# The identity made on VectorE instead of through DRAM, and idle products of one kind, in a two-layer attention and expert kernel

## The chip, the cores and the metric

The kernel runs on one core of one Trainium2 chip. The metric is device time in microseconds (us) of one execution, the median of several. Five engines work side by side and wait for one another on semaphores: TensorE (PE; PEld is its weight load), VectorE (DVE), ScalarE (ACT), GpSimd (POOL) and SyncE (SP), which here only issues DMA transfers. In the names of rows SPq, ACTq and POOLq are these engines' own issuing of DMAs. TensorE has two clock levels, 1.2 and 2.4 GHz; a granted clock of 1.00 in a table means the upper one, 0.50 the lower.

## The reference

x has 1024 rows of 128 numbers, the context 6404 rows of 128. Four blocks follow one another, each added to x:

```
x = x + L0_xattn(layernorm(x), ctx, ctx, mask, ...)   # 16 heads of depth 8, softmax over 6404 keys
x = x + L0_ffn(layernorm(x), ...)                     # 31 gelu experts, top 3 by softmax, one shared; + its own input
x = x + L1_xattn(layernorm(x), ctx, w_sim, b_sim, W_qv, b_qv)   # co-attention in both directions, then one product of 4 x 128 features
x = x + L1_ffn(layernorm(x), ...)                     # silu-gated shared expert and the best one of 32 by argmax
```

All is in float32; scores are computed from bfloat16 parts that add up to the float32 numbers.

## The kernel before, in words

Every engine has one program, written out by hand in order; there is no scheduler. What one engine writes for another is guarded by a semaphore that the writer raises and the reader waits for. The order of work on an engine is the order of the lines in its program.

**Preparation (0 to about 90 us).** x is loaded as 128 partitions of 8 rows. The context is loaded in four pieces of key tiles (`CONTEXT_PIECES`: tiles 0 to 3, 4 to 15, 16 to 31, 32 to 49) and a tail of 4 rows. TensorE turns each group of four tiles (`turn_ctx`, L633 to L643) by transposes against the identity `ident`; ScalarE copies the result to `c_T` (L1119); TensorE multiplies it with the key weights (`keys`, L645 to L651); ScalarE and VectorE split the keys in three bfloat16 parts (L1121 to L1133, L1372 to L1384); SyncE spreads these over the rows of `kbuf` by DMA (L356 to L373). In between stand the mask, which needs two transposes (L703, L704) and a chain of small VectorE operations (L1355 to L1362), and the layer norm of x (L1325 to L1341), whose result is turned (L706) and becomes the queries. From the fourth group on, maxima of scores are taken (`max_pair` on TensorE, `maxima` on VectorE), which the softmax needs ahead of its exponentials.

The identity comes to TensorE in three steps. VectorE clears 129 columns of `turned` and sets the first to 1 (L1350, L1351). SyncE stores these 128x129 numbers as one run in DRAM (L333); read again in rows of 128, the ones lie on the diagonal. SyncE waits for the store (L339) and loads them into `ident` (L340). In SyncE's queue context piece 0 is issued between the store and the load, and the mask and the other pieces behind the load. TensorE waits for the identity before anything else (L614).

**Attention of the first layer (to about 1263 us).** 32 passes, one for each head and half of the queries. In each pass 51 key tiles: TensorE computes scores (L748), ScalarE takes exponentials (L1192), TensorE weighs the values with them (L755), and VectorE takes the maxima of a later pass (L1392) from further score products (L669).

**Projection and feed-forward entry (about 1263 to 1290 us).** The heads' sums are normalised, turned (L816) and multiplied with the output weights (L819). VectorE adds the residual (L1445) and makes the next layer norm; meanwhile TensorE has nothing to compute and runs idle products, whose results nobody reads: `keep_warm_tiled` (L621 to L631) and four of `keep_warm` (L617 to L619). `keep_warm(bank, n)` multiplies the identity with itself n times in float32; each appears in the trace as two instructions. `keep_warm_tiled` runs 38 bfloat16 products of 512 columns on the parts of the queries, on strips of 64 or 14 rows at row positions 0, 32, 64 and 96. Then the normalised x is turned (L827), the router's logits are computed (L831), the first hidden products of the experts follow (L838), seven more idle products (L862) and the outputs (L866). VectorE makes the gates from the logits (L1454 to L1473) with exponentials by ScalarE (L1219), and adds each expert's output times its gate (L1485). Behind the feed-forward layer stands another layer norm, and beside it `keep_warm(4, 27)` (L894).

**Second layer (1400 us to the end).** Co-attention with the same turned context, then the sorted experts.

The names: `c_nat` (context as loaded) lies in `kbufs`, so the trace calls the context's load kbufs<-in_ctx_dram. `turned` is a buffer that is used again later in the kernel.

Of the kernel before, what the change touches and what calls it, by code (L numbers as in the profile page):

```python
# [14 lines left out]
F32 = mybir.dt.float32  # L15
BF16 = mybir.dt.bfloat16
ALU = mybir.AluOpType
# [3 lines left out]
P = 128  # L21
BANK = 512
# [14 lines left out]
STRIP = 32  # L37
# [90 lines left out]
def build_program(nc, x, ctx_in, mask, wq, bq, wk, bk, wv, bv, wo, bo, ws1, bs1, ws2, bs2, we1, be1, we2, be2,  # L128
                  wr, br, w_sim, b_sim, w_qv, b_qv, gate_w, sh_gate, sh_up, sh_down, rt_gate, rt_up, rt_down, out):
    ctx = ExitStack()  # L130
    with ctx:
        def sb(name, shape, dt=F32):
            return ctx.enter_context(nc.sbuf_tensor(name, shape, dt))

        def sem(name):
            return ctx.enter_context(nc.semaphore(name))

        def dram(name, shape, dt):
            return nc.dram_tensor(name, shape, dt, kind="Internal").ap()
# [12 lines left out]


        mask_rows = dram("mask_rows", [6, KPAD], BF16)
        diagonal = dram("diagonal", [P * (P + 1)], F32)

# [4 lines left out]
        ident = sb("ident", [P, P])  # L163
# [4 lines left out]
        turned = sb("turned", [P, TOKENS])  # L168
# [4 lines left out]
        q_parts = sb("q_parts", [P, 3, TOKENS], BF16)  # L173
# [104 lines left out]
        ps = ctx.enter_context(nc.psum_tensor("ps", [P, 8, BANK], F32))  # L278
# [2 lines left out]

        names = """ident_done tail_zeroed mask_padded qones_ready slots_ready zeros_ready diag_ready diag_stored ones_ready values_ready sel_ready
        x_loaded wk_loaded wq_loaded w_loaded mask_loaded mask_turned mask_least maskparts_ready mr_stored
        ffn_w_loaded chain var_ready std_ready xn_ready turn_ready turn_copied ctxT_ready ctxT_copied k_ready
        k_read k_rest k_mid q_ready kparts_ready qparts_ready res_ready max_ready max_free neg_ready
# [8 lines left out]
        S = {n: sem(n) for n in names}  # L296
# [32 lines left out]
        @block.sync  # L329
        def _(sp):  # L330
            sp.dma_start(x_nat[:, :, :], x[0].rearrange("(p t) d -> p t d", t=TT)).then_inc(S["x_loaded"], 16)
            sp.wait_ge(S["diag_ready"], 1)
            sp.dma_start(diagonal.rearrange("(p n) -> p n", n=P + 1), turned[:, 0:P + 1]).then_inc(S["diag_stored"], 16)  # L333

            def load_context(a, b, done):
                sp.dma_start(c_nat[:, a:b, :], context_rows[:, a:b, :]).then_inc(done, 16)

            load_context(*CONTEXT_PIECES[0], ctx_loaded[0])
            sp.wait_ge(S["diag_stored"], 16)  # L339
            sp.dma_start(ident[:, :], diagonal[0:P * P].rearrange("(p n) -> p n", n=P)).then_inc(S["ident_done"], 16)  # L340
            m = mask[0, 0, 0, :]
            sp.wait_ge(S["mask_padded"], 1)
            sp.dma_start(maskp[:, 0:FULL], m[0:FULL * P].rearrange("(p t) -> p t", t=FULL)).then_inc(S["mask_loaded"], 16)
# [267 lines left out]

        @block.tensor
        def _(pe):
            pe.wait_ge(S["ident_done"], 16)  # L614


            def keep_warm(bank, n):  # L617
                for _ in range(n):
                    pe.matmul(ps[:, bank, 0:P], ident[:, :], ident[:, :], start=True, stop=True)  # L619

            def keep_warm_tiled():  # L621
                a, b = q_parts[:, 0, :], q_parts[:, 1, :]
                for i in range(6):
                    pe.matmul(ps[:, 4 + i % 2, :], a[i % 2 * 64:i % 2 * 64 + 64, 0:P], b[i % 2 * 64:i % 2 * 64 + 64, 0:BANK], start=True, stop=True)
                for i in range(8):
                    pe.matmul(ps[:, 4 + i % 4, :], a[i % 4 * 32:i % 4 * 32 + 14, 0:P], b[i % 4 * 32:i % 4 * 32 + 14, 0:BANK], start=True, stop=True)
                for j in range(3):
                    for i in range(4):
                        pe.matmul(ps[:, 4 + i, :], a[i % 2 * 64:i % 2 * 64 + 64, 0:P], b[i % 2 * 64:i % 2 * 64 + 64, 0:BANK], start=True, stop=False)
                    for i in range(4):  # L630
                        pe.matmul(ps[:, 4 + i, :], a[i * 32:i * 32 + 14, 0:P], b[i * 32:i * 32 + 14, 0:BANK], start=False, stop=True)  # L631

            def turn_ctx(s):  # L633
                if s >= 2:
# [182 lines left out]
            for t in range(TT):  # L817
                wait_turned(pe, 2, t)
                last = pe.matmul(ps[:, 2 + t // 4, (t % 4) * P:(t % 4 + 1) * P], turned[:, t * P:(t + 1) * P], w_o[:, :],  # L819
                                 start=True, stop=True)  # L820
            last.then_inc(S["attn_ready"], 1)


            keep_warm_tiled()
            keep_warm(7, 4)
            pe.wait_ge(S["xn_ready"], 2)
            turn(pe, xn, 0)  # L827
            pe.wait_ge(S["ffn_w_loaded"], 16 * 11)
            for t in range(TT):
                wait_turned(pe, 3, t)  # L830
                last = pe.matmul(ps[:, 4, t * 32:t * 32 + experts0], xnT[:, t * P:(t + 1) * P], w_r[:, :],  # L831
                                 start=True, stop=True)
# [64 lines left out]
            for t in range(TT):  # L897
                wait_turned(pe, 4, t)
                last = pe.matmul(ps[:, 5, 2 * t:2 * t + 1], xnT[:, t * P:(t + 1) * P], cols[:, 2:3], start=True, stop=True)
# [98 lines left out]
            for t in range(TT):  # L998
# [3 lines left out]
                last = pe.transpose(ps[:, 6 + t // 4, (t % 4) * P:(t % 4 + 1) * P], xn[:, t, :], ident[:, :])  # L1002
                if t % 4 == 3:
                    last.then_inc(S["turn_ready"], 1)
            for t in range(TT):
                wait_turned(pe, 5, t)
                last = pe.matmul(ps[:, 4 + t // 4, (t % 4) * 32:(t % 4 + 1) * 32], xnT[:, t * P:(t + 1) * P], w_gate1[:, :],
                                 start=True, stop=True)
# [305 lines left out]
        def _(dve):  # L1314
            links = [0]

            def link(ins):

                links[0] += 1
                ins.then_inc(S["chain"], 1)  # L1320
                dve.wait_ge(S["chain"], links[0])
# [25 lines left out]
                link(dve.tensor_copy(mid, rest))  # L1347
                return dve.tensor_tensor(lo, rest, mid, ALU.subtract)

            link(dve.memset(turned[:, 0:P + 1], 0.0))  # L1350
            dve.memset(turned[:, 0:1], 1.0).then_inc(S["diag_ready"], 1)  # L1351
            dve.wait_ge(S["x_loaded"], 16)
            layernorm(x_nat)
            dve.wait_ge(S["mask_loaded"], 32)
# [17 lines left out]
            def rest_of_keys(s):  # L1372
                w = key_tiles_of(s) * P
                dve.wait_ge(S["k_read"], s + 1)
                if s >= 2:
                    dve.wait_ge(S["kparts_ready"], s - 1)
                dve.tensor_tensor(probs[:, 2 + s % 2, 0:w], probs[:, s % 2, 0:w], k_parts[:, s * BANK:s * BANK + w], ALU.subtract)\
                   .then_inc(S["k_rest"], 1)
# [27 lines left out]
            for s in range(3, STEPS + 2):  # L1406
                if s <= STEPS:
                    rest_of_keys(s - 1)
                if s >= 4:
                    split_keys(s - 2)  # L1410
                if s >= LAG:
                    maxima(s - LAG, 0)
                    maxima(s - LAG, 1)
                if s == 5:
                    dve.wait_ge(S["ident_done"], 16)
                    dve.tensor_reduce(sel[:, :], ident[:, :].rearrange("p (g d) -> p d g", d=STRIP), AX.X, ALU.add)\
                       .then_inc(S["sel_ready"], 1)
            for m in range(STEPS + 2 - LAG, MAX_STEPS):
# [47 lines left out]
            for t in range(TT):  # L1466
                last = dve.max(top8[:, t, :], lg[:, t, 0:E])
            link(last)
            link(dve.tensor_copy(sel8[:, :, 0:3], top8[:, :, 0:3]))
            for t in range(TT):  # L1470
                last = dve.match_replace(lg2[:, t, 0:E + 5], sel8[:, t, :], lg[:, t, 0:E + 5], 0.0)
# [171 lines left out]
            for half in range(2):  # L1643
# [3 lines left out]
                for t in range(4 * half, 4 * half + 4):  # L1647
                    last = dve.max(top8[:, t, :], lg[:, t, 0:E1])
# [3 lines left out]
                for t in range(4 * half, 4 * half + 4):  # L1652
                    last = dve.match_replace(lg2[:, t, 0:E1 + 7], sel8[:, t, :], lg[:, t, 0:E1 + 7], 3e38)
# [113 lines left out]
```

## Time and profile before

| what | time |
| --- | --- |
| median of 3 runs | 1760.74 us (1758.61 to 1761.64) |
| the profiled execution | 1760.29 us |
| its span, first to last instruction | 1758.5 us |
| TensorE busy | 1692.8 us, 96% |
| VectorE busy | 1292.1 us, 73% |
| ScalarE busy | 1125.6 us, 64% |
| mean granted clock of TensorE | 0.989 |

The span is the time between the first and the last instruction; the execution's time has 1.8 us around it. Times in rows are from the start of the span. A busy share is an average over stages with different limits: in the attention TensorE is busy all the time, in the first 90 us and around the layer norms it waits. Durations of matmul instructions are modelled and overlap, so a run of many is read from its start and its total.

### The profile page before, as it was taken

What the parts mean: (1) busy time and instruction counts of PE and PEld (TensorE: products, weight loads), DVE (VectorE), ACT (ScalarE), POOL (GpSimd) and SP (SyncE); (2) the same over time, 40 slices, a digit from 0 to 9 for tenths busy, and PEclk for the clock granted to TensorE, in tenths of its full rate; (3) what the DMA queues carried; (4) which work ended last, traced back from release to release, by engine and by line L of the source; (5) the groups of instructions that cost most, each with busy time, mean ns of one, the idle gap of its engine ahead of it and who ended that gap; (6) DMA issues with size and microseconds to landing.
All of it is one profiled execution on the core that took longest, in us unless ns stands there. A gap on an engine that the chain in (4) does not pass through costs nothing.

```text
span 1758.5 us, 27795 instructions
## 1 busy us (share of the span) xinstructions
PE 1692.8 (96%) x9954; PEld 719.6 (41%) x9955; DVE 1292.1 (73%) x1823; ACT 1125.6 (64%) x2255; POOL 115.8 (7%) x345
## 2 busy tenths in 40 slices
PE   5799999999999999999999999999999999999796
PEld 3532222222222222222222222332377767777686
DVE  6878888888888888888888888777266666666733
ACT  4467777777777777777777777667743355555332
POOL 0000001000010000000000000000000000000055
PEclk9999999999999999999999999999999999999999
DMA  3141120211202112021120211000211410000433
GB/s 112 31 49 19 23 30 11 34 18 22 30 12 34 14 18 26 4 27 14 18 26 5 27 14 18 4 3 1 88 25 40 124 51 1 1 1 20 126 117 100
DMA packets 57916, 58.93 MB, mean 34 GB/s; under 512 B 14153, under 2 KB 52761, under 8 KB 56169
## 3 DMA queue, kind: packets, MB, share of 16 engines
q1 hardware_dynamic: 53875, 51.10, 15.4%
q0 software_dynamic: 2752, 5.67, 1.0%
q8 instruction: 79, 1.29, 0.3%
q10 hardware_dynamic: 1152, 0.39, 0.2%
q14 instruction: 58, 0.48, 0.1%
HBM read 31.24 MB, written 6.33 MB: 21 GB/s over the span
## 4 chain that ended last, share of the span: by engine, by line
PE 88%; DVE 4%; ACT 3%; DMA 2%; issue 2%; SPq 0%; POOL 0%; POOLq 0%; ACTq 0%; DVEq 0%
PE ps L755 23%; PE ps L748 22%; PE ps L669 19%; PE ps L928 5%; PE ps L909 5%; PE ps L838 3%; PE ps L866 3%; PE ps L917 2%; DMA k_parts<-xs_sorted 1%; PE ps L1066 1%; ACT probs L1192 1%; DVE step_max L1392 1%; PE ps L685 1%; DMA kbufs<-in_ctx_dram 0%; PE ps L777 0%
## 5 line engine op out<-in xcount | busy, mean ns | idle before, releaser
L1392 DVE TENSOR_REDUCE step_max<-ps 128x2 f32<-128x1024 f32 (+1 forms) x832 | 963.3, 1200 | 210.1 <-PE ps L669 210.1
L1192 ACT ACTIVATE probs<-ps 128x512 f32<-128x512 f32 x1632 | 842.3, 604 | 281.8 <-PE ps L748 281.7
L748 PE MATMUL ps<-qbufs,kbufs 78*128 78x512 bf16 x1632 | 498.5, 382 | 3.3 <-ACT probs L1192 1.4
L669 PE MATMUL ps<-kbufs,qbufs 75*128 75x512 bf16 (+1 forms) x1664 | 490.5, 376 | 10.4 <-DVE step_max L1392 6.2
L755 PE MATMUL ps<-probs,v 128*9 128x512 f32 x3264 | 435.2, 595 | 0.0
L748 PEld LDWEIGHTS ps<-qbufs,kbufs 78*128 78x128 bf16 x1632 | 123.9, 96 | 533.3 <-ACT probs L1192 426.0
L669 PEld LDWEIGHTS ps<-kbufs,qbufs 75*128 75x128 bf16 x1664 | 162.0, 98 | 164.2 <-DVE step_max L1392 7.4
L1600 DVE COPY probs<-ps 128x512 f32<-128x512 f32 (+1 forms) x104 | 69.8, 671 | 86.0 <-PE ps L917 85.8
L755 PEld LDWEIGHTS ps<-probs,v 128*9 128x9 f32 x3264 | 49.4, 88 | 168.1 <-ACT probs L1192 143.5
L1249 ACT COPY k_parts<-ps 128x512 f32<-128x512 f32 (+1 forms) x104 | 59.2, 570 | 83.1 <-PE ps L909 82.9
L928 PE MATMUL ps<-kbufs,probs 128*128 128x128 f32 (+1 forms) x816 | 109.0, 277 | 0.1
L909 PE MATMUL ps<-c_T,ew 128*128 128x512 f32 (+1 forms) x208 | 102.4, 583 | 0.6 <-ACT k_parts L1249 0.6
L1485 DVE SCALAR_TENSOR_TENSOR res<-ps,gates,res 128x128 f32<-128x128 f32 x256 | 71.9, 344 | 40.2 <-PE ps L866 40.1
L928 PEld LDWEIGHTS ps<-kbufs,probs 128*128 128x128 f32 (+1 forms) x816 | 99.8, 191 | 1.5 <-DVE probs L1600 0.3
L1232 ACT ACTIVATE probs<-ps,b1s 128x512 f32<-128x512 f32 x64 | 43.9, 687 | 68.4 <-PE ps L838 68.4
L1261 ACT ACTIVATE probs<-k_parts,nmax 128x512 f32<-128x512 f32 (+1 forms) x104 | 73.6, 708 | 16.4 <-DVE nmax L1520 9.4
L866 PEld LDWEIGHTS ps<-kbufs,probs 128*128 128x128 f32 x512 | 67.1, 191 | 29.7 <-issue 29.6
L526 POOL CAST shift_part<-neg_max 128x4 bf16<-128x4 f32 x32 | 5.9, 185 | 1092.9 <-PE ps L748 605.3
L1515 DVE TENSOR_REDUCE chunk_max<-k_parts 128x1 f32<-128x512 f32 (+1 forms) x104 | 68.1, 656 | 4.5 <-ACT k_parts L1249 4.5
L917 PEld LDWEIGHTS ps<-ident,probs 128*128 128x128 f32 (+1 forms) x408 | 49.6, 140 | 50.1 <-issue 25.7
L866 PE MATMUL ps<-kbufs,probs 128*128 128x128 f32 x512 | 67.5, 275 | 0.0
L838 PE MATMUL ps<-xnT,kbufs 128*128 128x512 f32 x128 | 67.3, 610 | 0.0
(275 smaller groups left out, 901.6 us busy)
## 6 DMA issues: line engine op xcount, KB each, us to landing
kbufs<-k_parts SPq DMA_DIRECT2D x45, 306.0 KB
kbufs<-in_L_ffn_We_dram SPq DMA_DIRECT2D x62, 64.0 KB, 1.9
xs_sorted<-zeros POOLq DMA_DIRECT2D x39, 64.5 KB, 2.0
k_parts<-xs_sorted SPq DMA_DIRECT2D x9, 258.0 KB, 3.0
kbufs<-in_ctx_dram SPq DMA_DIRECT2D x2, 1152.0 KB
qbufs<-q_parts SPq DMA_DIRECT2D x96, 24.0 KB
kbufs<-in_ctx_dram SPq DMA_DIRECT2D x2, 1024.0 KB, 9.8
v<-L_ffn_routed_gate_w_dram SPq DMA_DIRECT2D x16, 128.0 KB, 2.5
```

The lines of the kernel that those rows point to most:

```text
L669: last = pe.matmul(ps[:, 3 + t, 0:w], qbuf[n % 3][0:ROW_SHIFT, t * P:(t + 1) * P], kbuf[h % 3][0:ROW_SHIFT, s * BANK:s * BANK + w], start= ...
L748: pe.matmul(ps[:, bank_of(place), :], kbuf[(n // 2) % 3][0:ROWS, t * P:(t + 1) * P], qbuf[n % 3][0:ROWS, :], start=True, stop=True).then_i ...
L755: pe.matmul(ps[j * STRIP:j * STRIP + DV, 7, :], v9[:, t, n // 2, :], probs[:, (KT * n + t) % SLOTS, :], start=(t < 4), stop=(t >= KT - 4), ...
L838: pe.matmul(ps[:, half, :], w1s[:, slot, :], xnT[:, half * HALF:(half + 1) * HALF], start=True, stop=True)\
L866: last = pe.matmul(ps[:, 2 + half, t * P:(t + 1) * P], hid[half][:, t * P:(t + 1) * P], w2s[:, slot, :], start=True, stop=True)
L909: pe.matmul(ps[:, c % 2, 0:width(c)], ew[:, :], c_T[:, c * BANK:c * BANK + width(c)], start=True, stop=True)\
L917: last = pe.transpose(ps[0:w, 2 + c % 2, k * P:(k + 1) * P], probs[:, c % 2, k * P:k * P + w], ident[:, :])
L928: last = pe.matmul(ps[:, 4, 0:P], probs[0:w, 2 + c % 2, k * P:(k + 1) * P], c_nat[0:w, 4 * c + k, :], start=(c == 0 and k == 0), stop=(c = ...
L1192: act.activation(probs[:, u % SLOTS, :], ps[:, bank_of(place), :], ACT.Exp, scale=SCALE)\
L1261: act.activation(probs[:, c % 2, 0:w], sims[:, c * BANK:c * BANK + w], ACT.Exp, bias=nmax1[:, 0:1], accum_out=dens[:, c:c + 1]).then_inc(S ...
L1392: dve.tensor_reduce(step_max[:, n % 2, 2 * pair:2 * pair + 2, s], ps[:, 3 + 2 * pair:5 + 2 * pair, 0:w], AX.X, ALU.max)\
L1485: last = dve.scalar_tensor_tensor(out=res[:, tt, :], in0=ps[:, 2 + half, t * P:(t + 1) * P], scalar=gates[:, tt, 4 * i + k:4 * i + k + 1], ...
```

## The change

Three things are edited. The diagonal in DRAM, its store and its load are gone, with the semaphores `diag_ready` and `diag_stored`. VectorE makes the identity by itself: it clears `ident`, writes the number d into column d of a block of 128x32 (32 memsets), transposes that block in squares of 32x32, and compares the two in four squares on the diagonal: where column number and turned column number are equal, the result is 1. And `keep_warm_tiled` with the four products behind it becomes 27 of `keep_warm`.

```
 sync:
             sp.dma_start(x_nat[:, :, :], x[0].rearrange("(p t) d -> p t d", t=TT)).then_inc(S["x_loaded"], 16)
-            sp.wait_ge(S["diag_ready"], 1)
-            sp.dma_start(diagonal.rearrange("(p n) -> p n", n=P + 1), turned[:, 0:P + 1]).then_inc(S["diag_stored"], 16)
...
             load_context(*CONTEXT_PIECES[0], ctx_loaded[0])
-            sp.wait_ge(S["diag_stored"], 16)
-            sp.dma_start(ident[:, :], diagonal[0:P * P].rearrange("(p n) -> p n", n=P)).then_inc(S["ident_done"], 16)
 tensor:
-            pe.wait_ge(S["ident_done"], 16)
+            pe.wait_ge(S["ident_done"], 1)
...
-            keep_warm_tiled()
-            keep_warm(7, 4)
+            keep_warm(7, 27)
             pe.wait_ge(S["xn_ready"], 2)
 vector:
-            link(dve.memset(turned[:, 0:P + 1], 0.0))
-            dve.memset(turned[:, 0:1], 1.0).then_inc(S["diag_ready"], 1)
+            dve.memset(ident[:, :], 0.0)
+            number, other = turned[:, 0:STRIP], turned[:, STRIP:2 * STRIP]
+            for d in range(STRIP):
+                last = dve.memset(turned[:, d:d + 1], float(d))
+            link(last)
+            link(dve.transpose(other, number))
+            for i in range(0, P, STRIP):
+                last = dve.tensor_tensor(ident[i:i + STRIP, i:i + STRIP], number[i:i + STRIP, :], other[i:i + STRIP, :], ALU.is_equal)
+            last.then_inc(S["ident_done"], 1)
             dve.wait_ge(S["x_loaded"], 16)
```

SyncE's queue at the start of the program; kbufs<-in_ctx is the context (pieces 0 to 3 and the tail), line numbers of the changed kernel are its own. Before:

```order
L331 DMA x_nat<-in_x_dram 128x1024
L333 DMA diagonal<-turned 128x129 [waits diag_ready]
L336 DMA kbufs<-in_ctx_dram 128x512
L340 DMA ident<-diagonal 128x128 [waits diag_stored]
L343 DMA maskp<-in_mask_Bx1x1xS_fk_dram 128x50 [waits mask_padded]
L344 DMA maskp<-in_mask_Bx1x1xS_fk_dram 4x1
L336 DMA kbufs<-in_ctx_dram 128x1536
L336 DMA kbufs<-in_ctx_dram 128x2048
```

And now, the same stretch of SyncE's queue:

```order
L330 DMA x_nat<-in_x_dram 128x1024
L333 DMA kbufs<-in_ctx_dram 128x512
L338 DMA maskp<-in_mask_Bx1x1xS_fk_dram 128x50 [waits mask_padded]
L339 DMA maskp<-in_mask_Bx1x1xS_fk_dram 4x1
L333 DMA kbufs<-in_ctx_dram 128x1536
L333 DMA kbufs<-in_ctx_dram 128x2048
```

Context piece 0 takes the place of the store, and nothing stands between it and the mask: the pieces no longer wait behind the load of the identity.

TensorE between the output projection (L819, now L802) and the first expert outputs; the L603 rows (now L598) are the transposes of the normalised x, L831 (now L813) the router's logits. Before:

```order
L624 MATMUL ps<-q_parts 128x512 x6
L626 MATMUL ps<-q_parts 128x512 x8
L629 MATMUL ps<-q_parts 128x512 x4
L631 MATMUL ps<-q_parts 128x512 x4
L629 MATMUL ps<-q_parts 128x512 x4
L631 MATMUL ps<-q_parts 128x512 x4
L629 MATMUL ps<-q_parts 128x512 x4
L631 MATMUL ps<-q_parts 128x512 x4
L619 MATMUL ps<-ident 128x128 x4
L603 MATMUL ps<-ident,xn 128x128 [waits xn_ready]
```

And now:

```order
L802 MATMUL ps<-w_o,turned 128x128 [waits turn_copied]
L802 MATMUL ps<-w_o,turned 128x128 x3
L614 MATMUL ps<-ident 128x128 x27
L598 MATMUL ps<-ident,xn 128x128 [waits xn_ready]
L598 MATMUL ps<-ident,xn 128x128 x7
L813 MATMUL ps<-w_r,xnT 128x31 [waits turn_copied,ffn_w_loaded]
```

One run of 27 products on the identity stands where eight groups of strips and four such products stood; what waits, and for what, is the same.

## Rows read from the trace of the kernel before

**Rows 1.** The page, the chain that ended last: shares of the span by engine.

```profile
PE 88%; DVE 4%; ACT 3%; DMA 2%; issue 2%; SPq 0%; POOL 0%; POOLq 0%; ACTq 0%; DVEq 0%
```

**Rows 2.** Timeline, 0 to 14 us: start, duration, engine, line, output<-input, [idle before <-releaser].

```profile
1.27 0.44 SPq L333 DMA_DIRECT2D diagonal<-turned  x1
...
1.75 0.44 SPq L336 DMA_DIRECT2D kbufs<-in_ctx_dram  x1
...
4.80 1.65 DVE L1328 BATCH_NORM_STATS2 stats<-x_nat 128x6 f32<-128x128 f32 x8 [3.60 <-DMA x_nat<-in_x_dram]
5.53 0.33 SPq L340 DMA_DIRECT2D ident<-diagonal  x1
...
6.80 1.75 SPq L336 DMA_DIRECT2D kbufs<-in_ctx_dram  x3
```

**Rows 3.** Timeline, 12 to 48 us: TensorE's starts, idle products, one VectorE operation.

```profile
12.53 1.12 PE L642 MATMUL ps<-ident,kbufs 128*128 128x128 f32 x4 [12.53 <-DMA ident<-diagonal]
...
14.50 1.11 PE L642 MATMUL ps<-ident,kbufs 128*128 128x128 f32 x4 [0.85 <-DMA kbufs<-in_ctx_dram]
...
19.97 0.28 DVE L1346 TENSOR_TENSOR acc_sb<-acc_sb 51x128 f32<-51x128 f32 x1
...
37.92 1.49 PE L619 MATMUL ps<-ident 128*128 128x128 f32 x6
...
42.28 0.83 PE L619 MATMUL ps<-ident 128*128 128x128 f32 x6
```

**Rows 4.** Chain in order of time, 0 to 70 us: start, duration, what.

```profile
6.80 7.65 DMA kbufs<-in_ctx_dram
```

**Rows 5.** Timeline, 1255 to 1300 us: the feed-forward entry.

```profile
1268.47 0.82 PE L624 MATMUL ps<-q_parts 64*128 64x512 bf16 x6
...
1275.17 1.09 PE L603 MATMUL ps<-ident,xn 128*128 128x128 f32 x8 [1.66 <-DVE xn L1338]
...
1276.60 3.51 PE L831 MATMUL ps<-w_r,xnT 128*128 128x31 f32 x16 [0.33 <-ACT xnT L1107]
...
1279.91 3.75 PE L838 MATMUL ps<-xnT,kbufs 128*128 128x512 f32 x4
...
1283.33 1.27 ACT L1232 ACTIVATE probs<-ps,b1s 128x512 f32<-128x512 f32 x2
...
1285.06 1.06 PE L866 MATMUL ps<-kbufs,probs 128*128 128x128 f32 x8
...
1286.61 1.13 DVE L1485 SCALAR_TENSOR_TENSOR res<-ps,gates,res 128x128 f32<-128x128 f32 x4
...
1288.57 1.05 PE L866 MATMUL ps<-kbufs,probs 128*128 128x128 f32 x8
```

**Rows 6.** Windows: length, engines' busy time, granted clock, DMA share, GB/s.

```profile
1268.00:1272.00 4.00, 4.00 (x39) 1.22 (x38) 3.25 (x15) 0.22 (x1) 0.00 (x0) 1.00 0.25 66
...
1277.00:1280.00 3.00, 3.00 (x16) 3.00 (x15) 0.00 (x0) 1.24 (x1) 0.00 (x0) 0.50 0.02 5
...
1405.00:1409.00 4.00, 3.52 (x26) 3.05 (x27) 2.23 (x3) 1.07 (x2) 0.29 (x1) 1.00 0.76 224
```

**Rows 7.** Timeline, 1255 to 1300 us: two memsets that follow each other.

```profile
1275.19 0.07 DVE L1450 MEMSET lg<- 128x8 f32 x1
1275.21 0.07 DVE L1451 MEMSET sel<- 128x8 f32 x1
```

**Rows 8.** DMA queues, 6 to 9 us: packets, MB, share of 16 engines.

```profile
q10 hardware_dynamic: 210, 0.10, 69.9%
```

**Rows 9.** Windows: 12 to 14.5 us, columns as in rows 6.

```profile
12.00:14.50 2.50, 1.12 (x5) 0.72 (x5) 0.21 (x1) 0.59 (x1) 0.00 (x0) 1.00 1.02 430
```

**Rows 10.** Timeline, 1396 to 1425 us: idle products, transposes, narrow products.

```profile
1398.65 6.19 PE L619 MATMUL ps<-ident 128*128 128x128 f32 x54
...
1405.24 1.09 PE L603 MATMUL ps<-ident,xn 128*128 128x128 f32 x8 [0.41 <-DVE xn L1338]
...
1406.57 1.95 PE L899 MATMUL ps<-cols,xnT 128*128 128x1 f32 x16 [0.24 <-ACT xnT L1107]
```

More of the change, by code:

```diff
@@ L154, in build_program @@
         mask_rows = dram("mask_rows", [6, KPAD], BF16)
-        diagonal = dram("diagonal", [P * (P + 1)], F32)
         xs_sorted = dram("xs_sorted", [tiles1 * P, XROW], F32)
@@ L278, in build_program @@
         ps = ctx.enter_context(nc.psum_tensor("ps", [P, 8, BANK], F32))
-        names = """ident_done tail_zeroed mask_padded qones_ready slots_ready zeros_ready diag_ready diag_stored ones_ready values_ready sel_ready
+        names = """ident_done tail_zeroed mask_padded qones_ready slots_ready zeros_ready ones_ready values_ready sel_ready
         x_loaded wk_loaded wq_loaded w_loaded mask_loaded mask_turned mask_least maskparts_ready mr_stored
@@ L619, in keep_warm @@
                     pe.matmul(ps[:, bank, 0:P], ident[:, :], ident[:, :], start=True, stop=True)
[L621 to L631, printed above, removed]
             def turn_ctx(s):
@@ L1414, in _ @@
                 if s == 5:
-                    dve.wait_ge(S["ident_done"], 16)
+                    dve.wait_ge(S["ident_done"], 1)
                     dve.tensor_reduce(sel[:, :], ident[:, :].rearrange("p (g d) -> p d g", d=STRIP), AX.X, ALU.add)\
```

## The prediction, made before the changed kernel ran

> **What bounds the kernel now.** I read the page's chain first: TensorE carries 88% of the work that ended last [rows 1]. What the change touches lies at both ends of the attention, so a gain counts only where it moves the start of TensorE's dense work. Then the timeline of the first 14 us, SyncE's queue above all. SyncE stores a diagonal at 1.27, issues context piece 0 at 1.75, stands still until 5.53, loads the diagonal back as the identity, and only then issues the mask and, from 6.80, context pieces 1 to 3 [rows 2]. The identity lands at 12.53, TensorE's longest wait. Four transposes follow, and then TensorE waits again: the next four start at 14.50, for context piece 1 [rows 3]. The chain in order of time agrees: it runs through 7.65 us from the issue of the context pieces, not through the identity [rows 4]. So the first gain is measured by piece 1 (6.80 + 7.65 = 14.45), not by the 12.5 us wait.
>
> The second place is the entry of the feed-forward layer. From 1268.47 TensorE runs idle products, 38 on strips of the query parts and four on the identity, and then waits 1.66 us for the normalised rows at 1275.17 [rows 5]. Behind it the granted clock is 0.50 (that is 1.2 GHz; it was 1.00 from 1268 to 1272) [rows 6]. The 16 router products take 3.51 us, the first four hidden products 3.75, and the first output product starts at 1285.06 [rows 5].
>
> The profiled execution took 1760.29 us: span 1758.5 plus 1.8 around it; the median of the three runs is 1760.74, 0.45 above. The sum is made against 1760.29.
>
> **The change, part by part: preparation.** Removed: two memsets, and a store and a load through DRAM with SyncE's wait between them. Added on VectorE: a memset of the identity, 32 one-column memsets, one transpose in blocks, four comparisons of 32x32. Memsets that follow each other start 0.02 us apart and last 0.07 [rows 7]: 32 of them are 0.7 us, or 2.2 if each waited for the one ahead. The other six have no row of their own; the nearest are the 0.07 of a small memset and the 0.28 of a tensor_tensor of 51x128 [rows 3, 7]. I take 0.2 each, 1.2 in all, since the work is nearer in size to the second. VectorE is free from 1.2 at the latest (4.80 less its wait of 3.60 [rows 2]), so the identity stands at 3.1, between 2.3 and 5.1. That is hidden: VectorE waits for x until 4.80 anyway, so the layer norm is 0.3 us late at worst, and TensorE's first transposes need context piece 0 besides. If the cover were gone, nothing would be lost until the identity came within 1.1 us of piece 1, the time of the four transposes ahead of it [rows 3].
>
> SyncE's queue loses two issues and the wait. Issues stand 0.48 apart (1.27 and 1.75 [rows 2]): piece 0 takes the place of the store at 1.27, the two mask loads come at 1.75 and 2.2, piece 1 at 2.7 instead of 6.80. When does it land?
> - Nearest row: its own 7.65 us again [rows 4]. 2.7 + 7.65 = 10.35 against 14.45: gain 4.1.
> - Low end: from 6 to 9 us ScalarE's queue (q10) keeps the DMA engines 69.9% busy with 0.10 MB, and SyncE's queue has no packet there [rows 8]. If it is these slow packets that set the landing, piece 1 lands when it did: gain 0. Less than that isn't to be had from this transfer, as no queue gets more to do.
> - High end: pieces 0 and 1 (1 MB) moved at the 430 GB/s of 12 to 14.5 us [rows 9] from the landing of x at 4.80: 2.4 us, so 7.2, gain 7.2.
> I take the nearest row and add half of q10's 2.1 us (0.699 x 3), since piece 1 now moves while q10 is busy: 11.4, gain 3.1.
>
> What follows piece 1 keeps its distance: keys, mask chain, splits and maxima wait for one another, not for a clock time, and the mask stands ahead of piece 1 in SyncE's queue. TensorE runs at half rate there: four transposes take 1.12 us, where eight take 1.09 at 1275.17 [rows 3, 5]. It is at half again at 37.92, where six idle products take 1.49, and not at 42.28, where they take 0.83 [rows 3]. Such stretches may fall on other work once all is shifted; I count nothing for them in the sum and 1.5 us either way in the range, about two such differences.
>
> **Idle products of one kind.** 27 products on the identity replace the 42. The same 27 already stand behind the feed-forward layer: 54 instructions, 6.19 us [rows 10]. From 1268.47 they end at 1274.66, inside the 1275.17 at which the rows come: nothing is delayed, and the idle time shrinks from 1.66 to 0.5 us. What the clock does then is read at that other place: 54 instructions, 0.41 us idle, eight transposes, 16 narrow products in 1.95 us, and the clock stays at 1.00 [rows 6, 10]. If it does so here, the router products take 1.95 instead of 3.51, 1.56 less. Logits, exponentials and the first Gelu (half of the 1.27 from 1283.33, so done at 1284.0) follow them: 1282.4; hidden products and the 14 idle instructions behind them gain more than that. The first output product moves from 1285.06 to 1282.5. The third, at 1288.57, needs the first addition, which needs the gates and ended at 1286.61 + 1.13 = 1287.74: now 1286.2 [rows 5]. So 2.4 us remain of 2.5. Bounds: 0 if the clock falls as before, 2.4 if it holds, and less than nothing in the last rival. I take 2.4, as the place of [rows 10] is the nearest.
>
> Sum: 1760.29 - 3.1 - 2.4 = 1754.8.
>
> **Rivals.**
> 1. The clock falls at the feed-forward entry all the same: 1760.29 - 3.1 = 1757.2. For it: it fell there before, in a stretch that ends with the same transposes and router products. Against: the other place, put together alike, held [rows 6, 10]. The Trainium skill ("TensorE: Matmul & The Clock Gate", Part 4) says that transposes don't count as busy for the clock as other products do; by that the stretch that doesn't count would run from 1274.66 to the end of the transposes at about 1276.3, three times the 0.5 us of idleness, and the clock could fall there. The eight transposes at 1405.24 didn't cost the clock, so the trace so far doesn't bear it out.
> 2. The transfer is set by the other queue, and the early issue gains nothing: 1760.29 - 2.4 = 1757.9. For it: the slow 6 to 9 us. Against: SyncE's queue had nothing to send then, so the rows don't show it being held. Rivals 1 and 2 together leave 1760.3.
> 3. Slower: the idle products run too long. If the clock is already at half when they start, six take 0.66 more (1.49 for 0.83 [rows 3]), so 54 instructions take 5.9 more and end at 1280.6. From five or so at half rate on they overrun the 0.5 us of room and hold up the transposes; the whole price is 5.4. 1760.29 - 3.1 + 5.4 = 1762.6. Against: 1.00 from 1268 to 1272 [rows 6].
>
> **How the numbers follow.** Chances: forecast 0.50, rival 1 0.25, rival 2 0.12, both together 0.07, rival 3 0.06. About 0.2% (3.5 us, so 1757.2 against the median) is what a measurement of this kernel tells from no change. The forecast's own range is 1752.5 to 1757.0, the sum with the 1.5 us and part of the way to the ends of the landing, and nearly all of it is faster (0.48). Rival 1 stands on the bound and gives half (0.13), rival 2 0.05: faster 0.66. Same: the rest of these and the double case, 0.29. Slower 0.05. The range goes from 1752.5 to 1759.9: it holds rivals 1 and 2 with their scatter, and leaves out the slower case, half of the double one and the outer part of the high end.
>
> **What would show it.** Right: identity done before 5 us; piece 1 issued near 2.7, TensorE's second group of transposes at 10.5 to 12.5; 54 idle instructions that end about half a microsecond before the transposes; the clock at 1.00 through the router products, these in 2 us. Wrong: the second group of transposes at 14 or later with the identity long there; rows of 0.50 behind the router products; idle products of more than 6.5 us.

## The result, and the profile after

The changed kernel took 1755.54 us, the median of 7 runs (1754.16 to 1756.98), against 1760.79 us of the kernel before, also 7 runs (1758.61 to 1761.64): ratio 0.9973, 95% interval 0.9964 to 0.9983. The same kernel timed once more, below, gave 1756.76 us and 0.9981 (0.9972 to 0.9990). So it is faster by 0.2 to 0.3%, 3.5 to 5.3 us. The forecast was 1754.8. The profiled execution took 1755.83 us, its span 1753.8.

The timeline of the kernel after, 0 to 14 us (start, duration, engine, line, output<-input, idle before it and what ended that), answers [rows 2, 3]:

```profile
0.90 0.17 DVE L1333 MEMSET ident<- 128x128 f32 x1 [0.90 <-PEq L1745]
1.02 0.82 DVE L1336 MEMSET turned<- 128x1 f32 x32
1.26 0.44 SPq L333 DMA_DIRECT2D kbufs<-in_ctx_dram  x1
...
1.87 0.21 DVE L1338 STREAM_TRANSPOSE turned<-turned 128x32 f32<-128x32 f32 x1
2.12 0.77 DVE L1340 TENSOR_TENSOR ident<-turned 32x32 f32<-32x32 f32 x4
...
2.68 1.30 SPq L333 DMA_DIRECT2D kbufs<-in_ctx_dram  x3
...
4.78 1.64 DVE L1310 BATCH_NORM_STATS2 stats<-x_nat 128x6 f32<-128x128 f32 x8 [1.89 <-DMA x_nat<-in_x_dram]
...
7.13 1.09 PE L625 MATMUL ps<-ident,kbufs 128*128 128x128 f32 x4 [7.13 <-DMA kbufs<-in_ctx_dram]
...
9.53 1.12 PE L625 MATMUL ps<-ident,kbufs 128*128 128x128 f32 x4 [1.31 <-DMA kbufs<-in_ctx_dram]
```

The identity stands at 2.89 (2.12 + 0.77), nearly two microseconds ahead of x. TensorE's long wait is now for context piece 0 (7.13), and the second group of transposes starts at 9.53, where it started at 14.50. The chain in order of time goes through the same transfer as in [rows 4], from 2.68 on:

```profile
2.68 6.80 DMA kbufs<-in_ctx_dram
```

and the chain that ended last, by engine on the page, is still TensorE's [rows 1]:

```profile
PE 88%; DVE 5%; ACT 3%; issue 2%; DMA 2%; SPq 0%; POOL 0%; POOLq 0%; ACTq 0%; DVEq 0%
```

The feed-forward entry in the timeline of the kernel after answers [rows 5]:

```profile
1261.99 2.05 PE L802 MATMUL ps<-w_o,turned 128*128 128x128 f32 x16 [0.24 <-ACT turned L1089]
...
1263.88 6.19 PE L614 MATMUL ps<-ident 128*128 128x128 f32 x54
...
1270.68 1.09 PE L598 MATMUL ps<-ident,xn 128*128 128x128 f32 x8 [0.61 <-DVE xn L1320]
...
1272.10 1.94 PE L813 MATMUL ps<-w_r,xnT 128*128 128x31 f32 x16 [0.33 <-ACT xnT L1089]
...
1277.89 1.16 PE L848 MATMUL ps<-kbufs,probs 128*128 128x128 f32 x8 [0.49 <-ACT probs L1214]
```

The router products take 1.94 us instead of 3.51, and the first output product comes 7.17 us earlier than in [rows 5]; 4.50 us of that was there at the projection already (1261.99 now, and in the timeline of the kernel before):

```profile
1266.49 2.05 PE L819 MATMUL ps<-w_o,turned 128*128 128x128 f32 x16 [0.24 <-ACT turned L1107]
```

But some 120 us later stands what the prediction did not see. The windows of the kernel after (columns as in [rows 6]) and its timeline at the entry of the co-attention:

```profile
1268.00:1288.00 20.00, 18.42 (x119) 14.09 (x118) 13.76 (x72) 9.17 (x13) 1.09 (x7) 1.00 0.11 27
...
1402.00:1404.00 2.00, 2.00 (x3) 0.84 (x3) 0.00 (x0) 0.22 (x1) 0.00 (x0) 0.50 0.88 244
1404.00:1406.00 2.00, 2.00 (x4) 0.50 (x2) 0.69 (x1) 0.94 (x2) 0.00 (x0) 0.70 0.89 262
```

```profile
1398.58 1.10 PE L598 MATMUL ps<-ident,xn 128*128 128x128 f32 x8 [0.40 <-DVE xn L1320]
1399.91 1.95 PE L881 MATMUL ps<-cols,xnT 128*128 128x1 f32 x16 [0.24 <-ACT xnT L1089]
1401.72 13.10 PE L891 MATMUL ps<-c_T,ew 128*128 128x512 f32 x26
```

The kernel before ran this stretch at 1.00 [rows 6, 10], its first 26 products of co-attention in 11.49 us:

```profile
1408.38 11.49 PE L909 MATMUL ps<-c_T,ew 128*128 128x512 f32 x26
```

Now the clock falls here. The gate products of the second layer, in the timelines of the kernel before and of the kernel after:

```profile
1654.77 1.92 PE L1007 MATMUL ps<-w_gate,xnT 128*128 128x32 f32 x16
1650.01 1.92 PE L989 MATMUL ps<-w_gate,xnT 128*128 128x32 f32 x16
```

The lead over the kernel before is 4.97 us at context piece 1, 4.50 at the projection, 6.66 where the first products of co-attention start (1408.38 - 1401.72), 4.76 at these gate products, 4.7 at the end. What the idle products won at the first norm was nearly gone behind the second.

### The profile page after: what moved, and what is told of

Same layout as the page of the kernel before. It is cut to its first block, busy times and chain, and to the rows that moved or that the text cites. A ratio compares the mean times of both kernels' runs of the same rounds, so it can differ in the third digit from the quotient of the medians.

```text
span 1753.8 us, 27846 instructions
## 1 busy us (share of the span) xinstructions
PE 1694.1 (97%) x9963; PEld 722.2 (41%) x9963; DVE 1293.5 (74%) x1859; ACT 1124.7 (64%) x2255; POOL 115.5 (7%) x345
## 4 chain that ended last, share of the span: by engine, by line
PE 88%; DVE 5%; ACT 3%; issue 2%; DMA 2%; SPq 0%; POOL 0%; POOLq 0%; ACTq 0%; DVEq 0%
PE ps L738 23%; PE ps L731 22%; PE ps L652 19%; PE ps L910 5%; PE ps L891 5%; PE ps L848 3%; PE ps L820 3%; PE ps L899 2%; PE ps L1048 1%; DMA k_parts<-xs_sorted 1%; ACT probs L1174 1%; DVE step_max L1382 1%; PE ps L668 1%; PE ps L760 0%; DMA kbufs<-in_ctx_dram 0%
```

## The experiments

Theory: the gain comes from context piece 1, issued 4.1 us earlier. The clock that the new idle products hold at the feed-forward entry is lost at the co-attention entry, so they bring nothing. Rivals: the early identity itself brings the gain; both parts bring something, and the fall at the co-attention entry was chance.

**Each part alone, and the kernel after once more.** The preparation alone: the kernel after with the idle products of before put back.

```
-            keep_warm(7, 27)
+            keep_warm_tiled()
+            keep_warm(7, 4)
```

> The identity made on VectorE, the context's pieces 1 to 3 issued at 2.7 us, but the idle products at the feed-forward entry those of the kernel before. Theory of the transfers (the gain of the preparation comes from context piece 1 landing 4.97 us sooner, and 4.5 us of it are left at the end of attention): about 4.5 us less than before, 1756.3. The idle products are worth 2.15 us at the feed-forward norm, of which 1.9 us were given back at the next norm: then this kernel is within 0.5 us of the kernel after (1755.5). If instead the clock at the co-attention entry is held here, as in the kernel before, and lost in the kernel after only because of the idle products ahead of the feed-forward part, the two differ by under 0.5 us as well, with router products of 3.5 us at the feed-forward entry and an entry of co-attention at granted clock 1.00; if it is lost here too, the time is 1758.2.

The products alone: the kernel before with `keep_warm(7, 27)`, the identity still through DRAM.

> The kernel before with only the idle products at the feed-forward entry changed to 27 of 128 x 128. The identity still goes through DRAM. If the change of the products alone keeps the clock up at the feed-forward entry, the router products take 1.95 us instead of 3.51 and the lead there is 2.2 us; with the clock at 1.00 through the co-attention entry too, the time is 1760.8 - 2.2 = 1758.6. If the clock falls at the co-attention entry as it did in the kernel after, 1.9 us go back: 1760.5. Rival (the clock falls at the feed-forward entry whatever fills the wait): 1760.8, router products of 3.5 us.

The identity early, but the context held back. `turned[:, P:2 * P + 1]` holds a diagonal as in the kernel before, and GpSimd waits for the load into the spare tile. SyncE's part of the edit; it holds back all that stands behind it in that queue, so the mask and pieces 2 and 3 as well as piece 1:

```
 sync:
+            sp.wait_ge(S["diag_ready"], 1)
+            sp.dma_start(diagonal..., turned[:, P:2 * P + 1]).then_inc(S["diag_stored"], 16)
             load_context(*CONTEXT_PIECES[0], ctx_loaded[0])
+            sp.wait_ge(S["diag_stored"], 16)
+            sp.dma_start(ew[:, :], diagonal[0:P * P]...).then_inc(S["spare_loaded"], 16)
```

> The kernel after, identity on VectorE at 2.9 us, but SyncE stores a diagonal, waits for it, and loads it into a tile that nothing needs before it issues context pieces 1 to 3, as the kernel before did. Theory of the transfers: piece 1 is issued near 6.8 us and lands near 14.5, the first maxima come near 31, and the 4.5 us of the preparation are gone: 1755.5 + 4.5 = 1760.0. Rival (the early identity itself gives the gain, because TensorE can begin on piece 0 sooner): 1755.5. If both share in it: between the two, and the stretch up to the first maxima tells how much.

The kernel after again:

> The kernel after once more, for a second profile. If the fall of the clock at the co-attention entry belongs to the kernel, granted clock 0.50 stands again over 3 to 4 us around the first co-attention products (13.1 us for the 26 products of the first group, against 11.5). If it is chance, the entry runs at 1.00 in this profile and the execution is about 1.9 us shorter than the first one (1753.9 instead of 1755.8).

Measured, against 1760.33 us of before (33 runs): the preparation alone 1755.95 us, ratio 0.9978 (0.9969 to 0.9987); the products alone 1760.26, 0.9996 (0.9987 to 1.0005); the context held back 1759.94, 0.9995 (0.9986 to 1.0004); the kernel after 1756.76, 0.9981 (0.9972 to 0.9990). As far as these intervals reach, the preparation is the whole gain, and the early identity without an early queue behind it is worth nothing that can be measured. The timeline of the kernel with the held context shows why:

```profile
2.17 0.77 DVE L1349 TENSOR_TENSOR ident<-turned 32x32 f32<-32x32 f32 x4
...
6.43 1.09 PE L632 MATMUL ps<-ident,kbufs 128*128 128x128 f32 x4 [6.43 <-DMA kbufs<-in_ctx_dram]
6.71 1.97 SPq L336 DMA_DIRECT2D kbufs<-in_ctx_dram  x3
...
13.81 1.12 PE L632 MATMUL ps<-ident,kbufs 128*128 128x128 f32 x4 [6.29 <-DMA kbufs<-in_ctx_dram]
```

TensorE starts 6.1 us earlier than in [rows 3], and then waits 6.29 us for piece 1. Work done ahead of the wait that ends last moved nothing here. That piece 1, and not the mask or a later piece, is what counts in the queue is read from this wait and from the chain, not from a run that moves piece 1 alone.

The expectation for the preparation alone also held a test that surprised: with the old idle products the clock should have fallen at the feed-forward entry, as in [rows 5, 6]. It did not: router products 1.94 us, and the fall came at the co-attention entry, there longer than in the kernel after (timeline of that kernel):

```profile
1270.44 1.94 PE L826 MATMUL ps<-w_r,xnT 128*128 128x31 f32 x16 [0.33 <-ACT xnT L1102]
...
1400.50 14.25 PE L904 MATMUL ps<-c_T,ew 128*128 128x512 f32 x26
```

So I wanted more profiles of the old idle products, and a kernel without any.

**The kernel before again, the preparation alone again, and no idle products.**

> The kernel before, for a second profile. If the fall of the clock at the feed-forward entry belongs to its idle products, it stands there again: the 16 router products take near 3.5 us, and the granted clock is 0.50 behind them. If it is chance, as the same idle products in the kernel with the new preparation let one think (router products 1.94 us, clock 1.00), the fall may stand at the co-attention entry instead, where all four kernels of the first set had it.

> The kernel with the preparation of after and the idle products of before once more, for a second profile. So far the tiled idle products stood in three profiles: the clock fell behind them at the feed-forward entry in the two of the kernel before, and held in the one of this kernel. If the kind decides, it falls here (router products 3.2 to 3.5 us) and the co-attention entry runs at 1.00; if where the stretch happens to lie decides, either can come. Where it holds at the feed-forward entry, the co-attention entry falls (13 to 14.3 us for its first 26 products), if the two are coupled as in all profiles so far but the one with closed gaps.

```
-            keep_warm(7, 27)
             pe.wait_ge(S["xn_ready"], 2)
```

> The kernel after without any idle products at the feed-forward entry. Theory that idle products of either kind hold the clock there and the remaining fall is displaced to the co-attention entry: here the clock falls at the feed-forward entry (router products 3.5 us, first expert products at half clock), and the first output product comes about 2.2 us later than in the kernel after; the co-attention entry, 120 us on, then runs at 1.00 as in the kernel before, and gets 1.9 us back: 1756.2 in all, no difference from the kernel after. If the two falls do not depend on each other: 1758.3. If idle products are of no account for the clock at all: router products 1.95 us and 1756.2.

The first two ran once each, 1758.15 and 1756.22 us, so they serve for their profiles. In the kernel before the clock fell again at the feed-forward entry (router products 3.16 us), and so, this time, it did with the preparation alone (3.06 us). Both ran the first 26 products of co-attention in 11.49 us. Without idle products the clock fell for longer (timeline of that kernel):

```profile
1270.58 1.97 PE L598 MATMUL ps<-ident,xn 128*128 128x128 f32 x8 [6.64 <-DVE xn L1319]
1272.46 3.59 PE L812 MATMUL ps<-w_r,xnT 128*128 128x31 f32 x16
```

It took 1758.01 us, 0.9989 (0.9980 to 0.9998), 1.3 to 2.5 us more than the two medians of the kernel after; the intervals overlap. That is the number expected if the two falls don't depend on each other, yet the co-attention entry did not fall here (11.49 us): that saved its 1.9 us, and the fall at the first entry cost more than the 2.2 us supposed (143.44 us from the projection to the co-attention, against 139.7). In the profiles idle products at that norm are worth 2.0 us as against none (390.05 and 388.02 us in the last column of the table below); whether they are the old or the new ones shows in where the clock falls, and not in the whole time.

**The idle time closed.** Twenty-nine products instead of 27, at both norms or at the second alone:

```
-            keep_warm(7, 27)
+            keep_warm(7, 29)
...
-            keep_warm(4, 27)
+            keep_warm(4, 29)
```

> The kernel after with 29 idle products of 128 x 128 in place of 27 ahead of the transposes at both norms, which closes the idle time of 0.61 and 0.40 us there to about 0.4 and 0.2. If those gaps let the clock fall at the co-attention entry, it is held: 1756.2 - 1.9 = 1754.3. If the clock falls for another reason, no difference: 1756.2, with the first 26 products of co-attention at 13.1 us or more.

> The kernel after with 29 idle products at the co-attention norm alone (the feed-forward norm keeps 27). If the idle 0.40 us there let the clock fall at the co-attention entry, it holds here as with both gaps closed: first 26 co-attention products 11.5 us, and 1.9 us less than after where it holds. If the gap at the feed-forward norm, 125 us earlier, is what mattered, the clock falls here as in after: 13.1 us, 1756.2.

With both: 1755.28 us, 0.9978 (0.9968 to 0.9988), which cannot be told from the kernel after. Its twelve runs fall into two heaps, 1752.5 to 1755.5 and 1757.9 to 1758.6; the profile is of a run in the lower one (1754.18), and there the clock held at both entries (timeline):

```profile
1400.70 11.49 PE L891 MATMUL ps<-c_T,ew 128*128 128x512 f32 x26
```

With the second alone: 1755.19, 0.9965 (0.9952 to 0.9977), and the clock fell at the co-attention entry all the same, although TensorE no longer waits ahead of the transposes there. The timeline of that kernel:

```profile
1399.01 1.09 PE L598 MATMUL ps<-ident,xn 128*128 128x128 f32 x8
1400.34 1.95 PE L881 MATMUL ps<-cols,xnT 128*128 128x1 f32 x16 [0.24 <-ACT xnT L1089]
1402.15 13.10 PE L891 MATMUL ps<-c_T,ew 128*128 128x512 f32 x26
```

The idle 0.4 us is not the cause, then: the last experiment below closed that gap too (at the first norm 0.16 to 0.17 us stay with 29 products), and fell there as well. The profiles side by side, in us, all read from timelines; "second layer" is the time from the first projection product (1261.99 in the kernel after) to the gate products of the second layer:

| kernel | idle products at the feed-forward norm | router products | first 26 of co-attention | projection to co-attention | projection to second layer |
| --- | --- | --- | --- | --- | --- |
| before | strips | 3.51 | 11.49 | 141.89 | 388.28 |
| before, again | strips | 3.16 | 11.49 | 141.89 | 388.29 |
| preparation alone, again | strips | 3.06 | 11.49 | 141.90 | 388.53 |
| preparation alone | strips | 1.94 | 14.25 | 140.18 | 389.63 |
| none | none | 3.59 | 11.49 | 143.44 | 390.05 |
| after | identity, 27 | 1.94 | 13.10 | 139.73 | 388.02 |
| after, again | identity, 27 | 1.94 | 13.10 | 139.74 | 387.98 |
| products alone | identity, 27 | 1.94 | 14.39 | 140.04 | 389.38 |
| context held | identity, 27 | 1.94 | 13.05 | 139.74 | 387.72 |
| both gaps closed | identity, 29 | 1.94 | 11.49 | 139.72 | 386.36 |

Read by columns: the products on the identity held the clock at the first entry in each of the nine profiles that have them (the four that are not in the table show the same 1.94 us, and 13.10 in the next column); those on strips in one of four. Where the clock held at the first entry, it fell at the second, with one exception in ten; where it fell at the first, it held at the second, four times in four. The local gain is 2.15 us in the fifth column (141.89 - 139.74), and in the last 0.3 us in the two profiles of the kernel after; with the products alone that column is 1.1 us worse than before. Without the second fall the gain would be 1.9 (388.28 - 386.36, one profile).

The two sorts of idle products differ in more than their kind: those on strips leave TensorE idle for 1.66 us ahead of the transposes, the 27 on the identity for 0.61. No run has the one kind with the other's idle time, so which of the two holds the clock at the first entry is not shown.

**ScalarE's queue held back.** w_v, w_o, bv_row and bo_row are issued behind ScalarE's work on the first pieces, at 15.9 to 17.3 us, instead of 2.7 to 4.3.

```
-            for dst, src in [(w_v[:, :], wv), (w_o[:, :], wo), (bv_row[:, :], row(bv)), (bo_row[:, :], row(bo))]:
-                act.dma_start(dst, src).then_inc(S["w_loaded"], 16)
...
             cast_keys(0)
+            for dst, src in [(w_v[:, :], wv), (w_o[:, :], wo), (bv_row[:, :], row(bv)), (bo_row[:, :], row(bo))]:
+                act.dma_start(dst, src).then_inc(S["w_loaded"], 16)
```

> The kernel after, with ScalarE's four loads that the preparation doesn't need at once (w_v, w_o, bv_row, bo_row; queue q10) issued only behind its copies of the first context pieces and of the normed x, near 18 us instead of 2.7 to 4.9. In the kernel after, q10 took 10.7 to 12.0% of the DMA engines' time while context pieces 1 to 3 came in, q1 82 to 88%. If that share is taken from the pieces, piece 1 lands up to 0.7 us sooner (6.8 us of landing x 0.11), near 8.8 instead of 9.53, piece 3 as well, and the time is 1755.5 or better against 1756.2. If the pieces fill what they can anyway, piece 1 lands at 9.5 and the time is 1756.2. The first theory is the one by which the prediction charged 1.05 us for q10.

The kernel took 1755.30 us, 0.9971 (0.9962 to 0.9981). Piece 1 is there at 9.36 us; in the other nine profiles with its early issue it came at 9.23 to 9.71, so those four loads cost it nothing that shows. The queues from 6 to 9 us in the kernel after answer [rows 8]:

```profile
q1 hardware_dynamic: 247, 1.00, 82.4%
q10 hardware_dynamic: 256, 0.08, 10.7%
```

and in the kernel with the loads held back:

```profile
q1 hardware_dynamic: 232, 1.10, 89.9%
q10 hardware_dynamic: 114, 0.01, 3.0%
```

It is q10's share that shrinks: alone it had 69.9% of the engines in such a stretch, for 210 packets and 0.10 MB [rows 8]; beside q1 it has 10.7%, for 256 packets and 0.08 MB. The Trainium skill ("DMA: Bandwidth & Descriptors", Queues, rings and completion order) says that an engine takes turns, packet by packet, between the queues that have work for it. The packet counts fit that (247 and 256). But q1's packets carry 4 KB each and q10's 0.3, so turns by packet are no equal shares of the time here (82.4% and 10.7%).

**GpSimd's first subtraction.** Both traces have a wait that the change does not touch. The timeline of GpSimd and TensorE in the kernel after:

```profile
80.23 0.19 POOL L524 TENSOR_TENSOR shift_rest<-neg_max,shift_part 128x4 f32<-128x4 f32 x1 [7.49 <-issue]
...
81.22 0.37 PE L676 MATMUL ps<-ident,shift_cols 128*12 128x128 f32 x1 [4.51 <-POOL shift_cols L529]
```

GpSimd stands still for 7.49 us with nothing to wait for that the profile shows, and TensorE waits 4.51 us for it. The edit puts one such instruction on unused tiles at the start:

```
+            pool.memset(shift_rest[:, :], 1.0).then_inc(S["pool_warm"], 1)
+            pool.wait_ge(S["pool_warm"], 1)
+            pool.tensor_tensor(shift_cols[:, 0, :], shift_rest[:, :], shift_rest[:, :], ALU.subtract)
```

> The kernel after, and GpSimd does one subtraction on tiles that nothing reads yet right behind its first memsets. If the 7.3 to 7.5 us that stand before its first subtraction of two tiles (near 80 us) are a cost of the first such instruction, they now fall near 5 us, where GpSimd has nothing else to do; TensorE no longer waits 4.5 us for the shift, and at most the half-clock stretch behind that wait goes too (3 us): 1756.2 - 4.5 = 1751.7, or down to 1748.7. If the wait belongs to that place and not to the first use: 1756.2.

The kernel took 1753.51 us, 0.9959 (0.9946 to 0.9973). The timeline of that kernel, GpSimd and TensorE:

```profile
16.18 0.19 POOL L518 TENSOR_TENSOR shift_cols<-shift_rest 128x4 f32<-128x4 f32 x1 [11.48 <-issue]
...
73.71 0.20 POOL L528 TENSOR_TENSOR shift_rest<-neg_max,shift_part 128x4 f32<-128x4 f32 x1
...
77.56 0.27 PE L680 MATMUL ps<-ident,shift_cols 128*12 128x128 f32 x1
```

The idle time has moved to the start, where nobody waits for it, and TensorE's wait is gone. Of the expected 4.5 us only some 2 to 3 arrived. The shift comes 3.7 us sooner (81.22 - 77.56), and then the clock fell for longer than in the kernel after: from there to the projection it is 1183.29 us here, 1180.77 there. The windows of this kernel; the last row is the kernel after, whose clock from 80 to 98 us was 0.81, where this kernel's was 0.72:

```profile
84.00:88.00 4.00, 2.60 (x10) 0.87 (x10) 2.79 (x3) 3.96 (x8) 0.00 (x0) 0.86 0.52 52
88.00:96.00 8.00, 8.00 (x27) 1.44 (x25) 4.30 (x4) 3.08 (x6) 0.00 (x0) 0.50 0.52 54
96.00:98.00 2.00, 2.00 (x11) 0.78 (x8) 0.29 (x1) 1.15 (x3) 0.00 (x0) 0.71 0.49 52
...
80.00:98.00 18.00, 15.39 (x73) 7.61 (x74) 11.40 (x10) 9.27 (x17) 3.01 (x5) 0.81 0.40 42
```

**Both together.** Early subtraction, 29 products at both norms.

> The kernel after with both things that helped: the early subtraction on GpSimd (alone 1753.5 against 1756.2) and 29 idle products at both norms (alone 1755.3, its runs falling into two heaps, 1752.5 to 1755.5 and 1757.9 to 1758.6). If the two add, 1753.5 - 0.9 = 1752.6 in the median, with runs down to 1750; if the clock that the one holds is lost elsewhere, 1753.5.

The kernel took 1751.84 us, 0.9950 (0.9933 to 0.9967), the lowest median of all; but its six runs fall into two heaps, 1745.96 to 1748.95 and 1754.73 to 1755.82, with the median between them. In its profile (1748.89 us) no stretch near 80 to 98 us was at half clock, and from the shift to the projection it took 1178.57 us:

```profile
80.00:98.00 18.00, 16.61 (x94) 5.87 (x95) 14.14 (x13) 13.40 (x25) 0.00 (x0) 1.00 0.49 51
1394.00:1400.00 6.00, 6.00 (x19) 2.98 (x19) 1.94 (x3) 1.54 (x3) 0.29 (x1) 0.72 0.83 250
```

The second row is the co-attention entry, where the clock fell in spite of the closed gap; from the projection to the gate products of the second layer it took 388.03 us, as in the kernel after. The 4.7 us that this profile is shorter from the shift to the projection (1183.29 - 1178.57) lie ahead of the only lines in which it differs from the kernel with the early subtraction. So they are not the work of the 29 products, and that the two edits add is not shown.

## Why the prediction came out as it did, step by step

**The identity and its cover: as predicted.** 2.89 us against 3.1. The 32 memsets took 0.82 (0.7 forecast), the transpose 0.21, the four comparisons 0.77: the 0.2 for each held. x still ended VectorE's wait, at 4.78.

**The landing of piece 1: mechanism right, size wrong.** Issued at 2.68 (2.7 forecast), as SyncE's order said. It landed at 9.5, not 11.4, and so ahead of the 10.5 to 12.5 named as a sign of being right. The failed term is the 1.05 us added for q10: with four of its loads held back piece 1 came no sooner than without, and the 70% of the engines that q10 had when alone [rows 8] were 10.7% beside the context. The base was a little long too: the 7.65 us of [rows 4] are 6.07 to 7.06 in the other three profiles that issue piece 1 at 6.7 to 6.9. Over all profiles piece 1 came at 13.8 (four with late issue) and 9.5 (ten with early issue), a gain of 4.3; at the projection 4.2 were left (1266.1 in the mean of those four, 1261.9 of the eight early ones without GpSimd's edit). So 4.2 stands where the sum has 3.1.

**What follows keeps its distance: nearly.** From piece 1 to the projection: 1251.1 to 1253.6 us in the four with late issue, 1251.1 to 1254.4 in those eight. The 1.5 us allowed for half-clock stretches that fall elsewhere was a little small. The half rate at 12.53 was read from durations; the granted clock of that stretch is 1.00 in [rows 9], so the two do not agree there, and no sum hangs on it.

**The feed-forward entry: right where it was forecast.** 54 instructions in 6.19 us, 0.61 us idle (0.5 forecast), clock 1.00, router products 1.94. The gain is 2.15 us at the start of co-attention, 2.4 forecast. That it is the kind of product that holds the clock, and not the shorter idle time, the runs do not separate.

**From there to the end: wrong.** This is the step that failed. The sum carried the 2.4 us to the end of the program. The clock then fell at the co-attention entry, and 1.9 of the 2.15 went back. The argument had leaned on that very place: it had kept the clock at 1.00 [rows 6, 10], so products put together alike would keep it at the first entry. They did, but the place itself was not a fixed thing: in the kernel before it came 120 us behind a fall, and all four profiles with a fall at the first entry hold there. Rival 1, that the fall comes anyway, named the wrong norm and had the right effect: 1757.2 by its sum, which charged the preparation with 3.1; with 4.2 it is 1756.1, inside what the two timings gave.

So the forecast of 1754.8 came near 1755.5 by luck, through two errors that offset each other: 1.1 us too little for the preparation, 2.1 too much for the products. As an account of where the gain lies, 3.1 and 2.4, it was wrong; the profiles of this kernel show about 4.2 and 0.3, and the products alone cannot be told from no change (0.9996, 0.9987 to 1.0005).

**The slower rival** did not come: the 27 products took 6.19 us in each of the seven profiles that have them at this norm, and ended 0.61 us ahead of the transposes.

**What stays open.** Why the clock falls at the second entry after it held at the first. Not the idle gap, since it fell with the gap closed in two kernels of three; the runs give no more than the coupling of the two places. The Trainium skill ("TensorE: Matmul & The Clock Gate", Part 1) says that the same kernel meets the gate at another phase from run to run; the two profiles of the preparation alone, 1.94 and 3.06 us for the same router products, would fit that, but no run shows it as the cause. The Trainium skill (the same page, Part 4) says that transposes do not count as busy for the clock like other products; that was one of the prediction's grounds for a fall at the first entry. With products on the identity none of the nine profiles shows one there, though transposes stand in all of them. Eight transposes stand ahead of the fall at the second entry too, so the runs do not rule them out there. What that fall costs is measured, from the start of co-attention to the gate products: where the clock held, five profiles took 246.4 to 246.6 us; where it fell, seven took 248.0 to 248.3, so 1.4 to 1.9 more, and two took 249.3 and 249.5, about 3 more.

## What to carry to other kernels

Where a wait ends, ask which of its causes lands last, and price the change by that one: the identity came almost 10 us sooner and was worth nothing measurable by itself, while the transfers queued behind it on SyncE were worth all of the gain that can be measured. A gain made by holding the clock at one place must be followed to the next place where work is thin, in more than one profile, before it stands in a sum. One profile shows one execution, too: two kernels here had runs in two heaps, 2.4 and 5.8 us apart. Look for an engine that stands still under "issue" with another waiting for it; here moving its first use to where nobody waits took that wait away.

## What the runs showed of the hardware that was not expected

GpSimd's first subtraction of two tiles stands still for 6.84 to 7.72 us in the twelve profiles that have it near 72 to 85 us, and for 11.48 and 10.32 us in the two that issue it at 4.7; the next ones start at once (73.71 in the kernel with the early subtraction). The Trainium skill ("GPSIMD Engine Reference", 2.1 Instruction dispatch) gives about 6 us, with no row of its own in a profile, to the first call of a newly loaded function; the traces agree in kind, with more time. That it is such a load was not shown by itself.

A queue of small packets that kept the DMA engines 70% busy when alone [rows 8] took 10.7% beside the context and did not delay it in a way that shows (9.36 us without four of its loads, 9.23 to 9.71 with them). The small loads paid instead: w_v took 8.2 us from issue to landing in the kernel after, 3.7 before, and bo_row 11.6 instead of 8.1; nothing reads w_v before 61 us.
